# A decoder layer on eight cores: means, mask and denominators by matmul, another order of attention units, and one joint between stages without a barrier

### Which function is being tuned?

```python
x = x + attention(layernorm(x)) @ wo        # 16 heads, 4 key/value heads, width 128, causal, T = 4096
x = x + ffn(layernorm(x))

# attention: softmax(scale * q k^T + causal mask) v, with q, k, v = layernorm(x) @ wq, wk, wv
# ffn: down(silu(gate(x)) * up(x)), widths 2048 and 8192, each product a quantised one:
def _qlinear(x, w):
    ws = mean(abs(w)) + 1e-5;  wq = clip(round(w / ws), -1, 1)
    xs = max(abs(x), row) / 127 + 1e-5;  xq = clip(round(x / xs), -128, 127)
    return (xq @ wq.T) * xs * ws
```

### Which lines change?

- Projection: columns of the first 512 tokens are loaded first, the first weights go to slots of their own (the buffers of wq), and the means of the first tokens are made by 16 fp32 matmuls with a matrix of ones. Later loads are ordered anew.
- Attention: the sizes of the units go 1, 3, 5, 7, 8, 6, 4, 2 for every key/value head (before: 8, 1, 7, 2, 6, 3, 5, 4 and its reverse); the ring of scores has 60 blocks in place of 40. The mask is added by a fourth matmul (identity times a bf16 mask) into the scores of a diagonal block. The reciprocal denominators are put on a diagonal and spread by one fp32 matmul with ones (D steps); the trip through HBM is gone. Key and value blocks 0 and 1 have two slots each, the others one. Loads for the sums of absolute values are issued two tiles ahead.
- Seven of the 16 tiles of wo and the first rows of attention's output are loaded while attention's last units run.
- The scale's sum and matmul lie at the start of the output projection; the two barriers before the gate stage are gone, its first three weight tiles are loaded once the last output product is done, and waits on the exact producers are put in.
- Down: four slots for raw weights (before: three), eight for residual rows (before: four), which reuse the slots of h and are loaded as a batch.

The diff, cut to its core:

```diff
-    out = [rows[0] + w[0] + xs[0] + [("T", 0)] + w[1]]
+    out = [xs[0] + w[0] + rows[0] + w[1] + [("T", 0)]]
...
         if j == 0:
-            it = rows[1] + sums(3) + xs[1] + [("T", 1)]
-        elif j == 1:
-            it = w[2] + sums(3)
-        elif j in (2, 3, 4, 6, 8):
+            it = rows[1] + w[2] + xs[1] + [("T", 1)]
+        elif j in (1, 2, 3, 4, 6, 8, 10):
             it = sums(8)
         elif j in (5, 7):
-            it = w[2 + (j - 3) // 2] + sums(4)
+            it = w[3 + (j - 5) // 2] + sums(4)
         elif j == 9:
-            it = w[5] + sums(4)
-        elif j == 10:
-            it = rows[2] + sums(4)
+            it = w[5] + rows[2]
         elif j == 11:
-            it = sums(1) + xs[2] + rows[3]
+            it = xs[2] + rows[3]
         elif j >= 21:
             it = [("T", 7)] * (j == 21) + sums(8)
         elif j % 2 == 0:
...
-SIZES = (8, 1, 7, 2, 6, 3, 5, 4)
-SIZES_B = (5, 4, 6, 3, 7, 2, 8, 1)
-UNITS = [(g, nb - 1) for g in range(4) for nb in (SIZES if g % 2 == 0 else SIZES_B)]
+
+UNITS = [(g, nb - 1) for g in range(4) for nb in (1, 3, 5, 7, 8, 6, 4, 2)]
 NU = len(UNITS)
-RING = 40
-S_END = [sum(4 * (i + 1) for _, i in UNITS[:n + 1]) for n in range(NU)]
+RING = 60
+F_END = [sum(4 * (i + 1) for _, i in UNITS[:n + 1]) for n in range(NU)]
 LEAD = 6
-
-
-def s_begin(n):
-    return S_END[n - 1] if n else 0
 
...
-                while ev and x + 1 >= (5 - len(ev)) * len(lst) // 5:
+                while ev and x + 1 >= 5 - len(ev):
...
+                SY.dma_start(out=rslot(it), in_=d_wk[it[2] * 128:(it[2] + 1) * 128, :]).then_inc(w0_in[it[2]], 16)
...
-                VE.wait_ge(mean_in, 16 * (t + 1))
+                if t:
+                    VE.wait_ge(mean_in, 16 * t)
+                elif q == 0:
+                    VE.wait_ge(mean_mm, 1)
+                    VE.tensor_scalar(mbc[:, :], pj[7][:, :], float(1.0 / DM), None, op0=OP.mult)
+                    VE.drain()
...
+        for q in range(4):
+            it = ("X", 0, q)
+            TE.wait_ge(raw_in[ring_no[it] % 4], raw_count(it))
+            for a in range(4):
+                last = TE.matmul(pj[7][:, :], ones[:, :], rslot(it)[:, a * 512:(a + 1) * 512],
+                                 start=(q == 0 and a == 0), stop=(q == 3 and a == 3))
+        last.then_inc(mean_mm, 1)
         for j, job in enumerate(JOBS):
...
         total = 4 * (i + 1)
-        first = min(S_END[n] + LEAD, S_END[min(n + 1, NU - 1)])
-        last = S_END[min(n + 1, NU - 1)]
+        last = F_END[min(n + 1, NU - 1)]
+        first = min(F_END[n] + LEAD, last)
         for p in range(total):
             want = first + min(last - first, -(-(last - first) * (p * 5) // (total * 4)))
-            while s < want:
-                yield ("S", s) + flat[s]
+            while f < want:
+                yield ("S", s) + flat[f]
+                f += 1
+                s += 1
+            if p == total - 1:
+                yield ("D", s, n)
                 s += 1
             yield ("T", m, n, p // 4, p % 4)
             m += 1
 
 
 ORDER = list(attention_order())
-N_STEP = 4 * sum(i + 1 for _, i in UNITS)
+S_END = [1 + max(st[1] for st in ORDER if st[0] == "S" and st[2] == n) for n in range(NU)]
+D_AT = [st[1] for st in ORDER if st[0] == "D"]
...
-            TE.matmul(out, ql, kh, start=False, stop=True).then_inc(a_s, 1)
+            if b < i:
+                TE.matmul(out, ql, kh, start=False, stop=True).then_inc(a_s, 1)
+            else:
+                TE.matmul(out, ql, kh, start=False, stop=False)
+                TE.matmul(bank[:, :], idb[:, :], mask[:, :], start=False, stop=True).then_inc(a_s, 1)
+
+        def denominators(s, n):
+            TE.wait_ge(a_den, n + 1)
+            TE.wait_ge(a_ev, s - 2)
+            TE.matmul(s_ps[s % 3][:, :], ones[:, :], diag[:, :], start=True, stop=True).then_inc(a_s, 1)
...
+            VE.tensor_scalar(dst, s_ps[s % 3][:, :], 1.0, NEG, op0=OP.mult, op1=OP.max,
+                             accum_out=cmx[:, mc:mc + 1]).then_inc(a_ev, 1)
             if b == i:
-                VE.tensor_tensor(dst, s_ps[s % 3][:, :], mask[:, :], op=OP.add).then_inc(a_ev, 1)
-                VE.wait_ge(a_ev, s + 1)
-                VE.tensor_scalar(dst, dst, 1.0, NEG, op0=OP.mult, op1=OP.max, accum_out=cmx[:, mc:mc + 1])
                 VE.drain()
                 m0 = mc - i
                 VE.tensor_reduce(nbias[:, (n % 2) * 4 + h:(n % 2) * 4 + h + 1], cmx[:, m0:m0 + i + 1], axis=AX,
                                  op=OP.max, negate=True).then_inc(a_bias, 1)
-            else:
-                VE.tensor_scalar(dst, s_ps[s % 3][:, :], 1.0, NEG, op0=OP.mult, op1=OP.max,
-                                 accum_out=cmx[:, mc:mc + 1]).then_inc(a_ev, 1)
+
+        def spread(s, n):
+            VE.wait_ge(a_s, s + 1)
+            VE.tensor_copy(dbc[:, :], s_ps[s % 3][:, :]).then_inc(a_ev, 1)
 
         def low(m, n, b, c):
...
+            for h in range(4):
+                last = VE.tensor_scalar(diag[:, h * 128:(h + 1) * 128], id32[:, :], rden[:, c + 4 + h:c + 5 + h], None,
+                                        op0=OP.mult)
+            last.then_inc(a_den, 1)
...
+    def early_loads():
+        SY.wait_ge(a_t, t_end(NU - 3))
+        for k in range(7):
+            SY.dma_start(out=sring[:, wo_place(k)], in_=d_wo[k * 128:(k + 1) * 128, :]).then_inc(wo_early[k], 16)
+        SY.wait_ge(a_s, S_END[NU - 1])
+        SY.wait_ge(o_st[0], 16 * 13)
+        SY.dma_start(out=qt[:, :], in_=d_o[0:128, :]).then_inc(ot_in[0], 16)
...
-            if a >= 1 and a + 1 < 64:
-                abs_load(a + 1)
+            if a + 2 < 64:
+                abs_load(a + 2)
...
-            if m % 8 == 5 and n_ab[0] < 64:
+            elif 8 * n_ab[0] <= m and n_ab[0] < 64:
...
+            if i == 6:
+                SY.wait_ge(op_mm, 32)
+                for n in range(3):
+                    g_load(n)
...
+        TE.wait_ge(sc_in, 1)
+        TE.matmul(oj[7][:, 0:3], ones[:, :], wsc[:, 12:15], start=True, stop=True).then_inc(sc_mm, 1)
...
+                rows_t = ot if i else qt
+                oh, ol = rows_t[:, oc:oc + 128], rows_t[:, oc + 2048:oc + 2176]
...
-    bar()
-    octx.close()
...
-    scale_dve()
-    scale_pe()
-
-    bar()
-    sctx.close()
-
...
-        VE.wait_ge(xs_in, 16)
-        VE.tensor_scalar(xsb[:, :], xsb[:, :], wsc[:, 0:1], None, op0=OP.mult)
+        VE.wait_ge(op_mm, 32)
         VE.memset(rmax[:, :], 0.0)
         scaled(0)
+        VE.wait_ge(xq_ev, 16)
...
+            if t == 1:
+                VE.wait_ge(xs_in, 16)
+                VE.tensor_scalar(xsb[:, :], xsb[:, :], wsc[:, 0:1], None, op0=OP.mult)
+                VE.drain()
...
-    draw = sb(dctx, "draw", 3 * 2048, F32)
+    draw = sb(dctx, "draw", 4 * 2048, F32)
     dq = sb(dctx, "dq", 3 * 2048, F16)
-    xd = sb(dctx, "xd", 4 * 512, F32)
+    xd = hraw
...
             if n < 16:
                 for f in range(4 * n, 4 * n + 4):
                     h_load(f)
-            if n == 8:
-                for r in range(4):
+            if n == 17:
+                SY.wait_ge(hq_set, 64)
+                for r in range(8):
                     x_load(r)
-            if n % 16 == 3 and n > 16:
+            if n % 16 == 5 and n > 16:
                 for r in range(8 * (n // 16 - 1), 8 * (n // 16)):
                     x_store(r)
-                    x_load(r + 4)
+            if n % 16 == 9 and n > 16:
+                for r in range(8 * (n // 16), 8 * (n // 16) + 8):
+                    x_load(r)
         for r in range(24, 32):
             x_store(r)
-            if r + 4 < 32:
-                x_load(r + 4)
-        for s in range(4):
```

More of the change, by code:

```diff
@@ L259, in build_nc @@
             counts[it[0]] = nth[it] + 1
-            if it[0] != "T":
+            if it[0] != "T" and it[:2] != ("W", 0):
                 ring_no[it] = len(ring_seq)
@@ new lines, in k_load, with v_load @@
+    def k_load(g, b0, b1):
+        if b0 and g:
+            SY.wait_ge(a_s, S_END[8 * g - 2])
+        elif g >= 2:
+            SY.wait_ge(a_s, S_END[8 * g - 9])
+        p0 = place(g, b0) * 128
+        SY.dma_start(out=kt[:, :].rearrange("p (x c) -> p x c", x=8)[:, :, p0:p0 + (b1 - b0) * 128],
+                     in_=d_k[g * 128:(g + 1) * 128, :].rearrange("p (x c) -> p x c", x=8)[:, :, b0 * 128:b1 * 128]
+                     ).then_inc(kv_in(k_in, g, b0)[0], 16)
+    def v_load(g, b0, b1):
+        if b0 and g:
+            SY.wait_ge(a_pv, t_end(8 * g - 2))
+        elif g >= 2:
+            SY.wait_ge(a_pv, t_end(8 * g - 9))
+        p0 = place(g, b0) * 1024
@@ L619, in a_sync @@
-        o_store(NU - 1)
+        k_load(0, 0, 2)
+        SY.dma_start(out=of[:, :], in_=d_mask).then_inc(cst_in, 16)
+        q_load(1)
+        k_load(0, 2, 8)
+        v_load(0, 0, 2)
+        q_load(2)
+        q_load(3)
+        v_load(0, 2, 8)
+        k_load(1, 0, 2)
+        v_load(1, 0, 2)
+        for n in range(1, NU + 1):
+            g = n // 8
```

(65 more changed lines are left out.)

251 lines of the change are left out of this document (113 added, 138 removed).

### Where does the old version spend its time?

One profiled execution on the slowest core, in us unless ns is written; L12 is line 12 of the kernel. 1 busy time (PEld: TensorE's weight loads), 2 busy tenths in 40 slices (PEclk: granted clock), 3 DMA queues, 4 the chain that ended last, 5 costly groups with the idle time before them and its releaser, 6 DMA issues.

```text
span 4318.1 us, 52566 instructions; the slowest of 8 cores (4121.4 to 4318.1 us)
## 1 busy us (share of the span) xinstructions
PE 3673.6 (85%) x17674; PEld 1788.9 (41%) x17674; DVE 2228.0 (52%) x3468; ACT 1890.7 (44%) x2100; POOL 323.2 (7%) x164
## 2 busy tenths in 40 slices
PE   3799897988968888877888859987999999578998
PEld 1344343433434445544454424433444444233443
DVE  5201142333047676655676643126888888575333
ACT  2433322333446666545565431016777777341000
POOL 2300132333100000000000000000000000000000
PEclk9899998999989999989999879998999999799999
DMA  7866698888754664563445165425666666397444
GB/s 220 224 212 195 197 221 182 232 219 220 245 141 74 89 113 81 100 103 71 65 82 90 18 201 81 68 49 200 218 221 212 222 214 221 124 330 243 162 150 145
DMA packets 226212, 697.00 MB, mean 161 GB/s; under 512 B 75424, under 2 KB 124704, under 8 KB 159904
## 3 DMA queue, kind: packets, MB, share of 16 engines
q1 hardware_dynamic: 216736, 626.53, 51.2%
q10 hardware_dynamic: 9216, 67.11, 8.5%
HBM read 609.58 MB, written 83.99 MB: 161 GB/s over the span
## 4 chain that ended last, share of the span: by engine, by line
PE 54%; DMA 24%; DVE 9%; issue 5%; ACT 4%; POOL 2%; SPq 1%; another core or an unknown queue 1%; DVEq 0%; ACTq 0%; POOLq 0%
PE gyz L1219 10%; PE gxw L1219 8%; PE dps L1403 5%; DMA abw<-wd 5%; DMA st<-stat 4%; PE t_ps L662 3%; PE pj L527 3%; PE pj L528 3%; PE pj L529 3%; DMA out<-xd 2%; DMA hraw<-h_sp 2%; PE oj L980 2%; PE oj L981 2%; PE oj L982 2%; DMA raw<-x_rows 2%
## 5 line engine op out<-in xcount | busy, mean ns | idle before, releaser
L1403 PE MATMUL dps<-dq,hq 128*128 128x512 f16 x2048 | 467.8, 391 | 100.2 <-DVE dq L1366 73.2
L774 ACT CAST ptb<-t_ps 128x512 bf16<-128x512 f32 (+1 forms) x576 | 306.9, 550 | 474.1 <-PE t_ps L662 392.0
L721 DVE TENSOR_TENSOR ptb<-t_ps,ptb 128x512 bf16<-128x512 f32 (+1 forms) x576 | 360.5, 643 | 258.2 <-ACT ptb L774 251.8
L662 PE MATMUL t_ps<-id_s,sring 128*128 128x128 f32 x2304 | 365.4, 284 | 25.1 <-ACT sring L785 25.1
L662 PEld LDWEIGHTS t_ps<-id_s,sring 128*128 128x128 f32 x2304 | 303.1, 148 | 145.6 <-issue 46.5
L714 DVE TENSOR_SCALAR_CACHE_REDUCE sring<-s_ps 128x512 f32<-128x512 f32 x448 | 292.4, 688 | 125.7 <-PE s_ps L652 96.8
L1403 PEld LDWEIGHTS dps<-dq,hq 128*128 128x128 f16 x2048 | 203.2, 100 | 364.7 <-issue 141.2
L680 PE MATMUL o_ps<-ptb,vt 128*128 128x512 bf16 (+1 forms) x576 | 217.5, 378 | 152.0 <-DVE ptb L721 147.1
L480 ACT ACTIVATE raw<-raw 128x2048 f32<-128x2048 f32 x128 | 244.1, 1907 | 178.9 <-DMA raw<-wu 129.5
L785 ACT ACTIVATE sring<-sring,nbias 128x2048 f32<-128x2048 f32 (+3 forms) x192 | 302.6, 1576 | 6.8 <-DVE nbias L711 6.7
L650 PE MATMUL s_ps<-kt,qt 128*128 128x512 bf16 x576 | 224.0, 389 | 69.0 <-DVE sring L714 39.3
(11 more groups left out here) (140 smaller groups left out, 6256.8 us busy)
## 6 DMA issues: line engine op xcount, KB each, us to landing
raw<-wg SPq DMA_DIRECT2D x64, 1024.0 KB, 11.4
raw<-wu SPq DMA_DIRECT2D x64, 1024.0 KB, 12.1
abw<-wd ACTq DMA_DIRECT2D x64, 1024.0 KB, 12.2
fraw<-wg SPq DMA_DIRECT2D x64, 1024.0 KB, 4.9
fraw<-wu SPq DMA_DIRECT2D x64, 1024.0 KB, 8.6
draw<-wd SPq DMA_DIRECT2D x64, 1024.0 KB, 7.0
raw<-x_rows SPq DMA_DIRECT2D x32, 1024.0 KB, 12.1
raw<-x_cols SPq DMA_DIRECT2D x32, 1024.0 KB, 14.9
```

The lines of the kernel that those rows point to most:

```text
L662: last = TE.transpose(t_ps[m % 3][:, h * 128:(h + 1) * 128], src, id32[:, :])
L721: VE.tensor_tensor(ptb[:, pc + 512:pc + 1024].rearrange("p (h q) -> p h q", h=4)[:, :, r:], t_ps[m % 3][:, :].rearrange("p (h q) -> p h q" ...
L774: SE.copy(ptb[:, pc:pc + 512].rearrange("p (h q) -> p h q", h=4)[:, :, r:], t_ps[m % 3][:, :].rearrange("p (h q) -> p h q", h=4)[:, :, r:] ...
L1403: last = TE.matmul(dps[i][:, :], hq[:, f * NTOK + i * 128:f * NTOK + (i + 1) * 128], dq[:, (n % 3) * 2048 + b * 512:(n % 3) * 2048 + (b + ...
```

### How long did it take before?

| | before |
|---|---|
| time, median of 3 runs | 4306.14 us (4291.39 to 4333.83) |
| the profiled execution's own time | 4319.98 us |
| its span on the slowest core (core 3) | 4318.1 us |
| spans of the 8 cores | 4121.4 to 4318.1 us |
| TensorE matmul busy | 3673.6 us (85%) |
| VectorE / ScalarE / GpSimd busy | 2228.0 (52%) / 1890.7 (44%) / 323.2 us (7%) |
| granted TensorE clock, core 3 | 0.941 of full speed |
| HBM traffic | 161 GB/s over the span |

### What was predicted before the run?

TensorE was taken to bound nearly every stage, the gain being its idle time. Terms of 50 + 80 + 45 + 38 + 30 = 243 us gave 4,063 us, raised to 4,085 us for new waits; range 4,010 to 4,190 us.

### What happened to the run time?

The kernel now needs 6.2% less time.

The kernel after the change takes 4029.28 us (median of 4 runs, 4028.22 to 4033.0). Its ratio to the kernel before is 0.9375, with a 95% interval from 0.9345 to 0.9404: 6.25% faster. The profiled execution took 4028.54 us, with a span of 4027.0 us on its slowest core (core 7) and spans from 4020.6 to 4027.0 us over the eight cores; before they ran from 4121.4 to 4318.1 us. So not only did the slowest core gain 291 us, the cores also came together in this execution: core 0 gained only 101 us. In two of the other three executions of the kernel after, one core is again 70 to 80 us faster than the slowest (3950.8 and 3954.6 us).

The account below looks back on a forecast made before the run.

Parts of the forecast that it names:

- The start of the projection: Projection: loading columns and weights first and making means by matmul saves about 50 us, later waits for statistics included.
- Attention, 80 us expected: Attention: mixed unit order and one VectorE pass less over diagonal blocks, against 55 us of new matmuls, net 80 us gained.
- End of attention to the end of the output projection: Between these points, dropping the denominators' last trip and having seven wo tiles at hand saves 45 us of 94.8 us.
- Output projection to gate: Last output product to first gate product: two barriers, the scale and the load go, saving 38 us of 58.6 us.
- Down, 30 us expected: Down stage: residual rows loaded as a batch give back about 30 us; TensorE idles 25.9 of 200 us there.
- The allowance for new waits: Whole kernel: some of the summed gain turns into new waits, so 4,085 us is taken in place of 4,063 us.

### Why was the prediction right, and which of its steps were not?

The prediction said 4,085 us, from 4,010 to 4,190 us, with a chance of 0.93 of being over 1% faster. The kernel takes 4029.28 us. The direction and the range held; the steps of its sum held less well, and that the range held is in part luck.

**The main cause.** The change gains most in attention: from the first scores to the last product with V, 1110.9 us in place of 1275.7, which is 165 of the 291 us between the two profiled spans. The largest single part there is the trip of the denominators through HBM: for each of 32 units 512 reciprocals were written in pieces of 4 bytes and read back spread over the partitions. Removed alone from the kernel before, it makes that kernel 81 us faster (4220.74 against 4301.63 us), of the 277 us that the whole change gives; put back alone into the kernel after, it costs 181 us; and its traffic alone, with nobody using what it brings, costs 111 us. With the trip, the DMA engines are busy 0.50 of the time in attention, without it 0.27, for about the same GB/s, and 1 MB tiles on another queue land in 12.2 us in place of 4.8. In the kernel before, ScalarE of core 3 waited 47.8 us for these tiles, and ScalarE and VectorE stood still for another 100.1 us without a cause in their core; with the trip removed 3.6 us and nothing are left. No engine of that core waited there for a load that SyncE issues, but for the first keys (26.4 us with the trip and 25.8 us without), so the later issue of SyncE's own loads behind the trip is no rival in the kernel before. It is one where the traffic is added to the kernel after: there 38.7 us of TensorE's waits on one core are for queries, and 25.6 us lie in the output projection.

What VectorE saves on the diagonal blocks comes next (58 us lost when the mask goes back to it; 69 us by the length of attention), then the order of the units (42 us lost with large beside small; 57 us by the length of attention). Loading the tiles for the absolute values earlier gives nothing (ratio 0.9337 without it, 0.9375 with it). The parts overlap and do not add up: the trip costs more in the new order, where small units follow one another and VectorE waits directly for its result, 113.2 us on core 3.

The trip does not slow every core. In the profiled execution before, cores 0 and 1 carried it too, never stood still, and did attention in 1158.4 and 1180.8 us; the other six took 1262.5 to 1286.1 us. With the trip alone removed all eight take 1195.5 to 1209.7 us. So the slowest core gains some 76 us, while the two quick ones lose 37 and 22 us to the work that replaces the trip. The time is that of the slowest core, and so it falls.

**The start of the projection, 50 us expected, 10 measured.** The step was: the engines do nothing for the first 50 us, and with the means of the first tokens made by matmul this time goes, the later waits for statistics included. The 10 us compare core 3 before with core 7 after; by the median of eight cores the projection is 2 us shorter. The engines do start earlier: TensorE is busy 66.72 us in the first 100 in place of 33.75. But in the second 100 it is busy 55.54 in place of 73.21. The waits of core 7 after in 0:300 name VectorE's evictions of the finished products:

```profile
PE pj L545 <- DVE evf L447: 44.5, 4, 23.0
...
PE pj L545 <- DVE wkl L427: 23.9, 1, 23.9
```

VectorE's own instructions say why the evictions are late, first before (core 3), then after (core 7), each with the first eviction (`evf`) as its second line:

```profile
139.16 12.79 DVE L416 TENSOR_TENSOR raw<-raw,mbc 128x2048 f32<-128x2048 f32 x4 [32.73 <-DMA mbc<-st]
...
161.95 0.68 DVE L442 TENSOR_TENSOR evf<-pj,rbc 128x512 f32<-128x512 f32 x1
```

```profile
143.73 12.76 DVE L421 TENSOR_TENSOR raw<-raw,mbc 128x2048 f32<-128x2048 f32 x4 [9.45 <-DMA mbc<-st]
156.41 0.68 DVE L447 TENSOR_TENSOR evf<-pj,rbc 128x512 f32<-128x512 f32 x1
```

In VectorE's fixed order the first eviction stands behind the subtraction of the means of the second 512 tokens, and these means still come through HBM (`mbc<-st`). The deviations that the eviction needs had been requested at 90.63 us and landed within 15.7 us; the means of the second block arrive no earlier than before, so the first products leave their banks 5.5 us earlier and not 50. The step that failed is the one from "does nothing for the first 50 us" to 50 us less: the change takes the trip away for the first block of tokens only, and the trip of the second block sets the pace. Later TensorE is ahead for a while and loses it again: it is busy 95.81 of 100 us from 600 in place of 70.43, then 75.07 in place of 94.07 in the next 100, and 88.36 in place of 100.00 from 1,100.

**Attention, 80 us expected, 165 measured.** The mechanism named was idle time of about 200 us that a better mix of unit sizes and one pass less of VectorE over diagonal blocks would give back, less 55 us of new matmuls. The mix and the mask did act as described (42 and 58 us lost without them). The term was sized at half because the trip entered the sum only where it stood last, at the end of attention; that it slowed the transfers of most cores during all of attention was not read from the trace. It could have been read there: in 1300:1500 before, the DMA engines were busy 0.50 of the time at 79 GB/s, and in 3900:4100 0.58 at 191 GB/s.

**End of attention to the end of the output projection, 45 us expected, 37 measured.** The step was that the last trip goes and that seven tiles of wo are there early. Right in mechanism: the chain of waits before has 15.53 and 5.43 us of the trip and then four waits for wo, 48.90 us in all; after, one wait for wo, 12.77 us, is left between the seven early tiles and the rest. One reading under it was wrong. The prediction took the product at 2594.66 us for the first output product, 94.8 us after the trip began; that is the first one on the chain of waits, and the first of all starts at 2541.0 us.

**Output projection to gate, 38 us expected, 13 measured.** From the last output product to gate products in a row it takes 43.5 us in place of 56.8. The prediction took the load of weights for gone with the barriers. Three tiles are indeed there early, and the first products begin 20.0 us after the last output product; then they stop, because the fourth tile is requested by SyncE only after the scales' store, 17.86 us, and takes 9.96 us more. The 58.6 us of the prediction, too, run to the products in a row and not to the first: before, that one started 41.8 us after the last output product.

**Down, 30 us expected, 64 measured.** The step was that residual rows, loaded as a batch, give back part of TensorE's idle time. The mechanism was right and the size half. Waits of VectorE for residual rows and weights before, in 3760:4318 on core 3:

```profile
DVE draw L1353 <- DMA draw<-wd: 99.7, 23, 26.1
DVE xd L1374 <- DMA xd<-x_sp: 58.0, 16, 4.6
```

After, in 3530:4027 on core 7:

```profile
DVE draw L1446 <- DMA draw<-wd: 45.3, 20, 24.3
...
DVE hraw L1467 <- DMA hraw<-x_sp: 1.0, 1, 1.0
```

TensorE's waits behind them fall from 27.0 us to none for residual rows and from 73.2 to 62.1 us for weights. The idle time was counted from one window, 25.9 of 200 us, and its 0.93 of granted clock beside it was not counted. In 3800:4000 the kernel after has TensorE busy for 200.00 us at a clock of 1.00. The end, from the last down product's start to the span's end, also shrank from 17.8 to 3.8 us, since all eight residual rows are there before the last products are.

**The allowance for new waits.** The terms added up to 243 us; 22 of them were taken off for waits that would appear. The projection and the way to the gate stage gave 65 us less than expected, the output projection 8 less, but attention and down gave 119 us more. The range held because errors of opposite sign met in the sum; with attention and down alone as measured and the rest as expected it would have been left at its lower end.

**What stays open.** Why ScalarE and VectorE stood still, up to 7.7 us at a time on core 3, is not shown. In 1260:2320 the five kernels without the trip's traffic have at most 3.6 us of it on a core. With the traffic it is 47 to 75 us on six cores before, 26 to 53 us on six cores with the trip put back, and 7 to 36 us on all eight with the traffic alone. The small "instruction" queues go through the same DMA engines, so late instructions are a candidate; no run here tests it. Nor is it shown what lets a core escape: cores 0 and 1 did so before, and in one run with the traffic alone two cores took 4032.0 and 3968.3 us, where the others took 4117.3 to 4127.7. Whether the writes of 4 bytes or the read-back of 256 KB for each unit does the harm was not separated, and neither was, in the 111 us of added traffic, contention from the later issue of SyncE's other loads.

### What carries over to other kernels?

A small round trip through HBM can cost far more than its own wait: look at the packets under 512 bytes and at the DMA share beside the GB/s, and ask what other transfers land late. Here a share of 0.50 at 88 GB/s, where 0.27 was enough for 86, was the sign. A value per partition that is needed along the free axis can be put on a diagonal and spread by one matmul with ones. That has a price of its own, which shows on the cores that the trip did not slow: attention became 22 to 37 us longer there. When a wait at the head of a stage is removed, follow the next resource to its own wait (here the second block's means, still fetched through HBM, and the fourth weight tile behind a store) before its whole length is booked as a gain.

### What did the runs show of the hardware that was not expected?

- 2 KB written in 4-byte pieces by SyncE take 15.53 us from issue to landing at the end of attention before, three times as long as 1 MB of wd takes in the kernel after (5.1 us). The Trainium skill, "DMA: Bandwidth & Descriptors", section "Measured (HBM→SBUF, 128 partitions, SWDGE, issued from GpSimd)", says of loads issued from GpSimd that those under 64 KB are dominated by their descriptors; this is a store from another queue, so the trace agrees in direction only.
- Some 16,500 more packets under 512 bytes in 1.3 ms on the queue of SyncE, with the read-backs of 256 KB that follow them, about double the landing time of 1 MB tiles on ScalarE's queue: 11.7 against 5.1 us, and 9.9 to 12.1 us when the traffic alone is added to the kernel after. The Trainium skill, the same page, section "Queues, rings and completion order", says that each DMA engine takes turns between the queues packet by packet; that fits, though no run here looks into a single engine.
- Cores of one execution of the same program can differ by 197 us: 4121.4 us on core 0 and 4318.1 us on core 3 before. Of this 117 us lie in attention, where core 0 waited 12.3 us for tiles and never without a cause, while core 3 waited 47.8 us and stood still 70.3 us on ScalarE; 60 us lie in the projection, before the denominators' trip begins (first scores at 1167.4 and at 1227.7 us). With the trip alone removed, attention differs by 3 us between these two cores and the projection still by 66 us, so the trip makes the first difference and not the second.
- Short idle times cost more than their length: in 3925:4320 before, TensorE was busy 344.70 of 395 us at a granted clock of 0.93; in 3700:4027 after, 323.54 of 327 us at 1.00. A matmul takes 0.224 us of busy time in the first stretch (1,538 of them) and 0.216 us in the second (1,500). That is about 13 us over the first stretch, by my estimate, beside its 50 us of idle time.
